# Layer 1's selective scan inside an expert stage: products with C on GpSimd, sums of pairs of states, chunks of two states

**Profile.** The page is one execution under the profiler, slowest core; times in us unless marked ns, Lnnn a source line. Parts: engine busy times, 40 slices in busy tenths (PEclk is TensorE's granted clock), DMA queues, the critical chain, the costliest instruction groups (busy, mean ns, idle before and its releaser), DMA issues.

```text
span 2129.1 us, 26428 instructions
## 1 busy us (share of the span) xinstructions
PE 1910.1 (90%) x10514; PEld 1147.9 (54%) x10514; DVE 1551.5 (73%) x1321; ACT 1054.3 (50%) x1428; POOL 504.0 (24%) x222
## 2 busy tenths in 40 slices
PE   3998997998887699989998999999946999999999
PEld 1777776777686355545554555455523444444444
DVE  3777866866865799999999999999975545433333
ACT  3786686685774355545554555455523223312222
POOL 1689578468583000010000000100000000000000
PEclk8999998999997799999999999999967999999999
DMA  4113214214112811151125111511122111121111
GB/s 162 63 48 133 86 43 159 93 36 151 61 36 65 330 55 55 56 217 55 55 97 215 55 55 50 222 55 55 45 84 79 60 42 38 59 99 60 60 59 39
DMA packets 92574, 185.69 MB, mean 87 GB/s; under 512 B 10994, under 2 KB 27634, under 8 KB 88370
## 3 DMA queue, kind: packets, MB, share of 16 engines
q1 hardware_dynamic: 92466, 184.20, 24.8%
HBM read 152.32 MB, written 31.85 MB: 87 GB/s over the span
## 4 chain that ended last, share of the span: by engine, by line
PE 39%; DVE 39%; issue 7%; ACT 7%; POOL 5%; DMA 2%; SPq 1%; DVEq 0%; ACTq 0%; POOLq 0%
PE ps L755 25%; DVE st L1494 12%; DVE st L1509 6%; DVE st L1500 6%; PE ps L650 5%; DVE st L1343 3%; POOL st L1686 3%; DVE pool L1528 2%; PE ps L670 2%; DVE x_sb L1536 2%; DVE pool L1515 2%; PE ps L576 1%; ACT pool L1173 1%; POOL bc L1677 1%; ACT dA L1023 1%
## 5 line engine op out<-in xcount | busy, mean ns | idle before, releaser
L755 PE MATMUL ps<-pool 128*128 128x512 f16 x3840 | 849.5, 380 | 47.5 <-DVE x_sb L1536 21.9
L755 PEld LDWEIGHTS ps<-pool 128*128 128x128 f16 x3840 | 374.6, 98 | 495.0 <-DVE x_sb L1536 31.1
L1686 POOL TENSOR_TENSOR st<-st,bc 128x1024 f32<-128x1024 f32 x128 | 315.9, 2472 | 173.2 <-DVE st L1343 172.8
L1343 DVE TENSOR_TENSOR_SCAN st<-dA,ps 128x1024 f32<-128x1024 f32 x128 | 291.5, 2280 | 83.5 <-PE ps L670 72.8
L650 PEld LDWEIGHTS ps<-bc,x_sb 128*128 128x128 f32 x2048 | 260.2, 203 | 65.8 <-issue 48.0
L1494 DVE TENSOR_TENSOR_SCAN st<-dA,st 128x2048 f32<-128x2048 f32 x64 | 283.5, 4430 | 1.7
L650 PE MATMUL ps<-bc,x_sb 128*128 128x128 f32 x2048 | 271.8, 289 | 10.3 <-DVE st L1343 9.1
L1141 ACT ACTIVATE dA<-pt,negA 128x511 f32<-128x511 f32 x256 | 161.8, 709 | 194.0 <-DVE st L1494 182.1
L1737 POOL TENSOR_TENSOR pt<-pt 128x512 f32<-128x512 f32 x16 | 49.0, 3065 | 766.4 <-DMA pt<-prep 766.4
L1023 ACT ACTIVATE dA<-x_sb,negA 128x511 f32<-128x511 f32 x256 | 170.0, 713 | 82.6 <-DVE st L1343 82.2
L1162 ACT ACTIVATE pool<-ps,b1s 128x512 f32<-128x512 f32 x128 | 87.7, 686 | 190.1 <-DVE pool L1528 176.8
(11 more groups left out here) (143 smaller groups left out, 2006.8 us busy)
## 6 DMA issues: line engine op xcount, KB each, us to landing
pool<-in_w SPq DMA_DIRECT2D x33, 1024.0 KB, 5.4
bc<-bc SPq DMA_DIRECT2D x32, 1024.0 KB, 10.2
bc<-bc SPq DMA_DIRECT2D x32, 512.0 KB, 4.3
pool<-in_W1T SPq DMA_DIRECT2D x9, 1024.0 KB, 7.7
bc<-in_W3T SPq DMA_DIRECT2D x9, 1024.0 KB, 9.9
pt<-prep SPq DMA_DIRECT2D x16, 512.0 KB, 6.2
pool<-w2h SPq DMA_DIRECT2D x16, 512.0 KB, 4.8
pool<-in_inw SPq DMA_DIRECT2D x8, 512.0 KB, 3.8
```

The costliest lines, as they stand in the source:

```text
L755: ins = mm(out, wt[a], tok[b], start=(first and m == 0), stop=(last_k and m == 2))
L1343: V.tensor_tensor_scan(flat(h0[:, m % NH]), flat(dA0[:, m % ND]), ps[:, o:o + 2 * L], 0.0, ALU.mult, ALU.add).then_inc(scan_done, 1)
L1686: G.tensor_tensor(h0[:, m % NH, :, :], h0[:, m % NH, :, :], cb0[:, NS * c:NS * c + NS, :], ALU.mult).then_inc(c_done, 1)
```

**Old kernel.**

- time, median of 3 runs: 2134.64 us (2130.68 to 2134.91)
- profiled execution: time, span: 2130.89 us, 2129.1 us
- TensorE matmul, weight load: 1910.1 us (90%), 1147.9 us (54%)
- VectorE: 1551.5 us (73%)
- ScalarE: 1054.3 us (50%)
- GpSimd: 504.0 us (24%)
- chain that ended last: PE 39%, DVE 39%, issue 7%, ACT 7%, POOL 5%, DMA 2%

**Task.**

```python
def _ssm_forward(hidden, z, ...):          # b = 4, L = 512, d_inner = 512, d_state = 16
    x = einsum('ed,bld->bel', in_proj_w, hidden)
    u = silu(conv(x, conv_w) + conv_b)
    dt_lo, Bm, Cm = split(einsum('ke,bel->bkl', x_proj_w, u))
    delta = softplus(einsum('er,brl->bel', dt_proj_w, dt_lo) + dt_proj_b)
    def step(state, xs):                   # scan over L
        state = state * exp(d_t[..., None] * A) + (d_t * u_t)[..., None] * B_t[:, None, :]
        return state, einsum('ben,bn->be', state, C_t)
    y = (ys + D[None, :, None] * u) * silu(z)

def _L0_ffn_ref(x, ...):
    _, sel = top_k((x @ gate_w.T).sum(axis=0), 2)
    h = gelu(einsum('nd,kdf->knf', x, w1[sel]) + b1[sel])
    y = einsum('knf,kfd->knd', h, w2[sel]) + b2[sel]
    return einsum('nk,knd->nd', softmax(router_logits[:, sel]), y)

x = x + tanh(g_xattn[0]) * _L0_xattn_ref(ctx_1024, layernorm(x))
x = x + tanh(g_ffn[0])   * _L0_ffn_ref(layernorm(x))
x = x + tanh(g_xattn[1]) * _L1_xattn_ref(ctx_1024, layernorm(x))
x = x + tanh(g_ffn[1])   * _L1_ffn_ref(layernorm(x))     # W1, W3, fwht, W2
```

**Patch.** In the expert stage the unit of layer 1's scan now goes in eight chunks of two states, as in layer 0. The product with B is written by VectorE to a PSUM pair of banks, the scan reads it from there and writes one of three SBUF slots, GpSimd multiplies by C, and in chunks 4, 5 and 6 GpSimd also adds the two states of the chunk, so that TensorE transposes one of them (4 transposes) and not two (8). The sums follow two chunks behind. GpSimd starts each product when VectorE's operands for the next chunk are done. Up projections have two PSUM banks (four before), down projections three as before. The addition of the bias b2, eight instructions in a row per expert, is spread over the weight groups. In layer 0's pipeline GpSimd adds the pairs of chunks 0, 2 and 4 of each unit. The three scan buffers share one SBUF tile `sc`.

The diff, without the re-cut buffers and semaphores:

```diff
     use_bank = {}
+    BANK_DOWN, BANK_Y, BANK_BX = 2, 5, 6
+    bx1 = v(ps, 512 * BANK_BX, NS * L, "p (n t) -> p n t", n=NS)
+    PAIRED, SUM_LAG = (4, 5, 6), 2
+    PAIRED0 = (0, 2, 4)
     HAD_STEPS = (1, 6, 10, 13, 22, 25, 28, 31)
...
             pe.wait_ge(c_done, m + 1)
-            for n in range(NS):
+            for n in range(1 if c in PAIRED0 else NS):
                 for k in range(TT):
...
         def sum_chunk(m):
-            u, c = m // NC, m % NC
-            s2 = u % 2
+            u, c = m // NCH, m % NCH
+            bk = bank[BANK_Y]
             if c == 0:
...
                     pe.wait_ge(y_out_ready, u)
-                pe.wait_ge(pt_in1[s2], 16 * (u // 2) + 16)
+                pe.wait_ge(pt_in1[u % 2], 16 * (u // 2) + 16)
                 if u == 0:
...
                 for t in range(TT):
-                    mm(bank[7][:, t * P:t * P + P], pt[:, s2, 0, t * P:t * P + P], diagD[:, u % ET, :],
+                    mm(bk[:, t * P:t * P + P], pt[:, u % 2, 0, t * P:t * P + P], diagD[:, u % ET, :],
                        start=(t == 0), stop=True, skip_group_check=True)
-            pe.wait_ge(p_ready[c % 2], m // 2 + 1 + CR_TWO)
-            for n in range(CH):
+            pe.wait_ge(c1_done, m + 1)
+            for n in range(1 if c in PAIRED else NS):
                 for t in range(TT):
-                    last = mm(bank[7][:, t * P:t * P + P], st[:, c % 2, n, t * P:t * P + P], ident[:, :],
+                    last = mm(bk[:, t * P:t * P + P], h1[:, m % NH1, n, t * P:t * P + P], ident[:, :],
                               is_transpose=True, start=False, stop=True, skip_group_check=True)
-            last.then_inc(st_free[c % 2], 1)
+            last.then_inc(sum1_done, 1)
+        def sums_after(p):
+            if p % 2 and p // 2 - SUM_LAG + NCH * w >= 0:
+                sum_chunk(p // 2 - SUM_LAG + NCH * w)
         for hf in range(2):
...
                         for f in range(FT):
-                            pe.wait_ge(h_full, 8 * w + 4 * g + f - 4 + 1 + CR_HID)
+                            n = FT * g + f
+                            pe.wait_ge(h_full, 8 * w + n - 2 + 1 + CR_HID)
                             for kd in range(KD):
-                                last = mm3(bank[f][:, :], [w1g[:, a, kd, f * P:f * P + P] for a in range(2)],
+                                last = mm3(bank[n % 2][:, :], [w1g[:, a, kd, f * P:f * P + P] for a in range(2)],
                                            [xT[:, a, kd, g * L:g * L + L] for a in range(2)], kd == 0, kd == KD - 1)
                             last.then_inc(up_done, 1)
-                            if g == 0 and f == 1 and w:
-                                sum_chunk(4 * w - 1)
-                            if g == 1 and f == 2:
-                                sum_chunk(4 * w)
+                            sums_after(n)
                     pe.wait_ge(w2_lo, w + 1 + CR_ONE)
...
                             for f in range(FT):
-                                last = mm3(bank[4 + n % 3][:, :], [hT[:, a, g, f, t * P:t * P + P] for a in range(2)],
+                                last = mm3(bank[BANK_DOWN + n % 3][:, :], [hT[:, a, g, f, t * P:t * P + P] for a in range(2)],
                                            [w2g[:, a, f, :] for a in range(2)], f == 0, f == FT - 1)
                             last.then_inc(down_done, 1)
-                            if n == 1:
-                                sum_chunk(4 * w + 1)
-                            if n == 6:
-                                sum_chunk(4 * w + 2)
-        sum_chunk(NC * NB * ET - 1)
+                            sums_after(2 * FT + n)
+        for m in range(STEPS - SUM_LAG, STEPS):
+            sum_chunk(m)
         end_phase(pe, 2)
...
...
-        def exps(b, et, c):
-            s, m = c % 2, 8 * b + 2 * et + c // 2
+        def exps(m):
+            u, c = m // NCH, m % NCH
             if c == 0:
-                act.wait_ge(pt_in1[et % 2], 16 * (2 * b + et // 2) + 16)
-            act.wait_ge(dA_free[s], m + CR_ONE)
-            exp4(s, pt[:, et % 2, 1, 1:], 1, et, c).then_inc(dA_ready[s], 1)
+                act.wait_ge(pt_in1[u % 2], 16 * (u // 2) + 16)
+            if m >= ND1:
+                act.wait_ge(scan1_done, m - ND1 + 1)
+            for n in range(NS):
+                last = A(dA1[:, m % ND1, n, 1:], pt[:, u % 2, 1, 1:], ACT.Exp, scale=negA[1][:, u % ET, NS * c + n:NS * c + n + 1])
+            last.then_inc(dA1_done, 1)
         def gelu(w, k, g, f):
...
             act.wait_ge(hid_lo, n - 2 + 1 + CR_TWO)
-            A(h32[:, f % 2], bank[f][:, :], ACT.Gelu_apprx_tanh, bias=b1s[:, k * FT + f:k * FT + f + 1], scale=1 / (S_X * S_W)).then_inc(h_full, 1)
+            A(h32[:, f % 2], bank[f % 2][:, :], ACT.Gelu_apprx_tanh, bias=b1s[:, k * FT + f:k * FT + f + 1], scale=1 / (S_X * S_W)).then_inc(h_full, 1)
             if f == 0:
...
             ins.then_inc(done, 1)
-        def scan(b, et, c):
-            s, m = c % 2, 8 * b + 2 * et + c // 2
-            dve.wait_ge(dA_ready[s], m + 1)
-            dve.wait_ge(bx_ready[s], m + 1)
-            V.tensor_tensor_scan(flat(st[:, s]), flat(dA[:, s]), flat(st[:, s]), 0.0, ALU.mult, ALU.add).then_inc(dA_free[s], 1)
-        def times_c(b, et, c):
-            s, m = c % 2, 8 * b + 2 * et + c // 2
-            dve.wait_ge(dA_free[s], m + 1 + CR_ONE)
-            V.tensor_tensor(st[:, s], st[:, s], bc[:, 1, CH * c:CH * c + CH, :], ALU.mult).then_inc(p_ready[s], 1)
-        def b_times(b, et, c):
-            s, m = c % 2, 8 * b + 2 * et + c // 2
+        def b_times(m):
+            u, c = m // NCH, m % NCH
             if c == 0:
-                dve.wait_ge(q1_ready, ET * b + et + 1)
-            if et == 0:
-                dve.wait_ge(bc_in[c], 32 * b + 32)
-            dve.wait_ge(st_free[s], m + CR_ST)
-            V.tensor_tensor(st[:, s], pt[:, et % 2, 2:3, :].to_broadcast([P, CH, L]), bc[:, 0, CH * c:CH * c + CH, :],
-                            ALU.mult).then_inc(bx_ready[s], 1)
+                dve.wait_ge(q1_ready, u + 1)
+            if u % ET == 0:
+                dve.wait_ge(bc_in[c // 2], 32 * (u // ET) + 32)
+            if m:
+                dve.wait_ge(scan1_done, m)
+            V.tensor_tensor(bx1, pt[:, u % 2, 2:3, :].to_broadcast([P, NS, L]), bc[:, 0, NS * c:NS * c + NS, :], ALU.mult).then_inc(bx1_done, 1)
+        def scan(m):
+            dve.wait_ge(dA1_done, m + 1)
+            dve.wait_ge(bx1_done, m + 1)
+            if m >= NH1:
+                dve.wait_ge(sum1_done, m - NH1 + 1)
+            V.tensor_tensor_scan(flat(h1[:, m % NH1]), flat(dA1[:, m % ND1]), flat(bx1), 0.0, ALU.mult, ALU.add).then_inc(scan1_done, 1)
         def lo_weights(hi, n, dst, done):
...
                     xt = x_sb[:, HTILES * (1 - hf) + t, :]
-                    V.scalar_tensor_tensor(out=xt, in0=bank[4 + t % 3][:, :], scalar=cf(t), in1=xt, op0=ALU.mult, op1=ALU.add).then_inc(evac_done, 1)
+                    V.scalar_tensor_tensor(out=xt, in0=bank[BANK_DOWN + t % 3][:, :], scalar=cf(t), in1=xt, op0=ALU.mult, op1=ALU.add).then_inc(evac_done, 1)
+                def add_b2(w, t):
+                    dve.wait_ge(b2_in, 16 * j + 16)
+                    dve.wait_ge(evac_done, 8 * w + CR_EV)
+                    xt = x_sb[:, HTILES * (1 - hf) + t, :]
+                    V.scalar_tensor_tensor(out=xt, in0=b2b[:, i], scalar=cf(t, cbias), in1=xt, op0=ALU.mult, op1=ALU.add).then_inc(b2_used, 1)
                 if j == 0:
                     dve.wait_ge(x_back, 32)
-                dve.wait_ge(b2_in, 16 * j + 16)
-                dve.wait_ge(evac_done, 32 * j + CR_EV)
-                for t in range(HTILES):
-                    xt = x_sb[:, HTILES * (1 - hf) + t, :]
-                    ins = V.scalar_tensor_tensor(out=xt, in0=b2b, scalar=cf(t, cbias), in1=xt, op0=ALU.mult, op1=ALU.add)
-                ins.then_inc(b2_used, 1)
-                dve.wait_ge(b2_used, j + 1 + CR_ONE)
                 for k in range(NG):
                     w = 4 * j + k
-                    b_times(j, k, 0)
-                    scan(j, k, 0)
-                    lo_hidden(w, 0, 0)
-                    times_c(j, k, 0)
-                    lo_hidden(w, 0, 1)
-                    lo_weights(w2_hi, w + 1, w2g, w2_lo)
-                    lo_hidden(w, 0, 2)
-                    b_times(j, k, 1)
-                    lo_hidden(w, 0, 3)
-                    scan(j, k, 1)
-                    lo_hidden(w, 1, 0)
-                    times_c(j, k, 1)
-                    lo_hidden(w, 1, 1)
-                    lo_hidden(w, 1, 2)
-                    lo_hidden(w, 1, 3)
-                    evac(w, 0)
-                    lo_weights(w1_hi, w + 2, w1g, w1_lo)
-                    evac(w, 1)
-                    b_times(j, k, 2)
-                    evac(w, 2)
-                    scan(j, k, 2)
-                    evac(w, 3)
-                    times_c(j, k, 2)
-                    evac(w, 4)
-                    b_times(j, k, 3)
```

(111 more changed lines are left out.)

**Predicted.** TensorE and VectorE were taken to bound the expert stage together, TensorE alone after the change. From 2134.6 us, 42 came off there (23 transposes, 19 idle time) and 8 in layer 0: 2085 us, range 2060 to 2115.

**Outcome.** Faster: a run takes 3.0% less time than it did.

The changed kernel takes 2068.3 us (median of 4 runs, 2064.99 to 2069.16) where the kernel before takes 2132.66 in the same runs: a ratio of 0.9695, 95% interval 0.9678 to 0.9712, so 64 us less.

What follows compares the result with a forecast made beforehand.

Steps and rivals of the forecast that it cites:

- Transposes in the expert stage: Expert stage: TensorE loses 12 of 64 transposes per weight group, 0.122 us each over 16 groups, 23 us.
- TensorE's idle time in the expert stage: Expert stage: about 55 us idle, mostly waiting for VectorE; a third, 19 us, comes back.
- VectorE's relief: Expert stage: C products move to GpSimd, scans and B products only split; VectorE falls some 9 us per weight group.
- Layer 0's pipeline: Layer 0: TensorE loses 23 us of transposes, GpSimd gets 59 us more; a third of the 23, 8 us, remains.
- The strongest way to the other side: Expert stage: GpSimd's 1024-wide products at 6.13 us plus additions take 58 us per group, about 2225 us; given little weight.

**Why the prediction was right in the whole and wrong in two terms.**

The time was forecast as 2085 us, 2060 to 2115, and came out at 2068.3, 64 us less than before. The main cause is the one named: VectorE set the pace of the expert stage, and the product with C was taken off it. With that product back on VectorE and no pairs of states, all else as changed, the kernel took 2155.3 us; with it on GpSimd, 2087.7; with the pairs as well, 2068.3. So 67.6 us lie in the engine of the product and 19.4 in the transposes. The eight smaller chunks and the spread addition of b2, without the move, left a kernel slower than before: its expert stage took 868.5 us, not 850.4.

- **Transposes in the expert stage, 23 us forecast:** 19.4 measured, by a kernel without the pairs, since TensorE had become the only bound. Right.
- **TensorE's idle time in the expert stage, 55 us, of which a third, put at 19 us (a third of 55 is 18), was to come back:** nearly all of it came back. The stage went from 850.4 to 778.6 us, by 71.8, of which 19.4 are the transposes and 52.4 remain. TensorE is busy for 200.00 of 200 us, where it was for 186.84. This is the term that was mis-sized most. The reasons given for keeping two thirds, two banks for the up projections and the hand-offs from VectorE over GpSimd to TensorE, cost nothing visible: sums follow two chunks behind, and no wait of TensorE is left between 1000 and 1200 us.
- **VectorE's relief, 9 us of work per weight group:** about 6. The forecast let the products with B and the scans keep their sums when cut in half. Products with B in 128 pieces take 184.6 us, not 146.0, and the scans 292.0, not 283.5. Without the pairs on GpSimd the same 128 products with B took 165.6 us: about half of their growth comes with the smaller pieces, half with GpSimd's additions beside them. The relief was enough: VectorE is idle for 5.8% of the stage and no longer in front. Work beyond that room comes back as time about one for one in two kernels: with the products with C back on VectorE, 70 us by this count and 67.6 measured, and with GpSimd's products started early, 132 and 138.8. In a third, with pairs in all eight chunks, it explains 22 of 49.7 us, and the rest is open.
- **Layer 0's pipeline, 8 us to be gained:** it lost. Without its 48 pairs the kernel took 2056.0 us, 12.3 less. The step that failed was to keep a third of TensorE's 23 us as a gain and to price GpSimd's additions, 59 us by the forecast's own sum, at nothing, with GpSimd busy for only 101.5 of 150 us. GpSimd's work has a fixed order, and its idle time doesn't lie where its work is waited for: some 5 of the 12 us go through the queue of SyncE, where a Hadamard block stands behind C rows that wait for GpSimd, and TensorE waited 6.57 us for that block; the rest remained with the queue reordered, one part of it where ScalarE waits 5.37 and not 2.24 us for GpSimd's share of delta.
- **The strongest way to the other side, products of 6.1 us on GpSimd and 2225 us:** it did not come. The 6.1 doubled a mean of 3.065 us in which most is waiting: in the kernel before, those 16 products took from 1.27 to 5.30 us, the long ones where VectorE's instructions with both inputs in SBUF, a scan for one, had started first and held them up until their end (lines below). In the changed kernel GpSimd's products take 2.36 us, since a wait starts them beside scans that read PSUM and additions from PSUM; the prediction touched this by saying that they start beside scans. Without that wait, and nothing else changed, the kernel took 2207.1 us: the mechanism was real, and the wait is worth 138.8 us. What grew most then were VectorE's own instructions, the addition of b2 from 0.74 to 2.84 us, the low part of the hidden layer from 0.68 to 1.20, the product with B from 1.44 to 1.79; GpSimd's product went from 2.36 to 2.87 us on average, not to 6.1.

One of those meetings in the kernel before: the scan ends at 1338.26, and GpSimd's product 1.05 us later.

```profile
1333.84 4.42 DVE L1494 TENSOR_TENSOR_SCAN st<-dA,st 128x2048 f32<-128x2048 f32 x1
...
1334.01 5.30 POOL L1737 TENSOR_TENSOR pt<-pt 128x512 f32<-128x512 f32 x1 [63.59 <-DMA pt<-prep]
```

By the traces the expert stage was forecast 30 us too little (42 against 71.8) and layer 0 17 us too much (8 gained against 8.8 lost up to the expert stage's start). The two partly cancel: that the total came within 17 us is in part luck, and it looks better founded than it was.

**What to carry to other kernels.**

Where two engines are both nearly full and one waits for the other, work taken from the one in front can bring back all of the waiting engine's idle time (here 13 us in 200); read that room as the gain, and take a share off only for a wait that can be named. Before giving GpSimd more work, look at what stands behind that work in its own order and in queues that wait for it, not at its busy share: 48 additions of 1.27 us cost 12 us on an engine that was idle for a third of the time. And, as a wait worth 138.8 us did here, place GpSimd's work beside VectorE instructions that read at most one operand from SBUF.

**What the runs showed of the hardware that was not expected.**

In these runs GpSimd and VectorE did not slow each other in general; when both of VectorE's inputs were in SBUF, one of them waited until the other's whole instruction was done. With GpSimd's products started early, one of them took 3.39 us, not 2.36, because a product on VectorE had gone first, and the addition on VectorE behind that one took 2.85 us, not 0.74, because GpSimd's product now went first. The scan with one input in PSUM kept 2.28 us beside GpSimd's products, and the addition from PSUM 0.73 to 0.74, in every kernel that was measured. The Trainium skill says on the page "SBUF — State Buffer", section "Who interferes with whom", that a VectorE instruction with two SBUF inputs contends with a GpSimd instruction that reads SBUF. By the same section of the Trainium skill, the port pair that the two share is an exclusive lock, and the order of issue decides who blocks. The traces agree: in four meetings the loser ended 0.56, 1.09, 1.12 and 4.29 us after the winner, a little less than its own duration when alone (0.74, 1.22, 1.27 and 4.41).

That it is the operand's place and not the operation shows in the scan: in the kernel before, with both inputs in SBUF, a scan of 2048 elements that met a GpSimd product of 1.27 us took 5.29 us, where those around it took 4.41 or 4.42. The timeline of the kernel before, GpSimd's product and the scan that met it:

```profile
1119.76 1.27 POOL L1737 TENSOR_TENSOR pt<-pt 128x512 f32<-128x512 f32 x1 [63.15 <-DMA pt<-prep]
1120.03 5.29 DVE L1494 TENSOR_TENSOR_SCAN st<-dA,st 128x2048 f32<-128x2048 f32 x1
```

The scan ends 4.29 us after the product's end at 1121.03. This is one meeting; in others of that kernel the scan had started first, and the product was the one held up, to as much as 5.30 us. VectorE doesn't always give way after one instruction: a GpSimd product of that kernel ran from 791.35 to 796.28 us, past a product and two low parts that VectorE made one right behind the other, all with both inputs in SBUF, and ended 1.13 us after the last of them:

```profile
791.35 4.93 POOL L1737 TENSOR_TENSOR pt<-pt 128x512 f32<-128x512 f32 x1 [46.12 <-DMA pt<-prep]
791.67 2.28 DVE L1500 TENSOR_TENSOR st<-st,bc 128x2048 f32<-128x2048 f32 x1
793.87 1.28 DVE L1528 SCALAR_TENSOR_TENSOR pool<-pool 128x512 f16<-128x512 f32 x2
```
